# Gated depthwise-convolution block on eight cores: both convolution groups of a step run back to back, in halves of the same two PSUM banks, with new instruction orders

## What was changed

From step 8 on (`MERGED = 8`, so from unit 10) the two units of a step run directly one after the other on TensorE. The even unit writes the first half of both banks of `p_c` and the odd unit the second half; only the even one waits for the reads of the pair before it. `silu_block` of the even unit waits until both units are through. Since `p_norm` shares its place with the odd unit, `sum_squares` waits one unit further. The last two units, rather than two of the last three, have the banks of `p_a`. The lists of all engines are put in another order, ahead of the loop, in it and behind it; the work in them stays the same. The core of the diff, cut (ahead of the loop and behind it all lists are reordered in the same manner):

```diff
@@ -18,6 +18,7 @@
+MERGED = 8
@@ -65,10 +66,15 @@
-    SPARE = UNITS_OF_CONV - 3
+    FIRST_UNIT = 2 * MERGED - 6
+    SPARE = UNITS_OF_CONV - 2
 
     def conv_bank(u, t):
-        return (p_a if u >= SPARE and u % 2 else p_c)[:, t, 0:TB]
+        at = TB if u >= FIRST_UNIT and u % 2 else 0
+        return (p_a if u >= SPARE else p_c)[:, t, at:at + TB]
+
+    def units_read(m):
+        return 2 * m - 11 if m >= MERGED + 3 else 2 * m - 12
...
@@ SyncE, the loop
-            for s in range(8, 30):
+            for s in range(MERGED, 30):
+                load(s + 4)
+                store(s - 6, 1)
                 gather_ms(s + 3)
-                load(s + 4)
                 move_z(*((s - 3, 0) if s % 2 == 0 else (s - 4, 1)))
+                store(s - 5, 0)
                 move_z(*((s - 4, 1) if s % 2 == 0 else (s - 3, 0)))
                 send_rinv(s + 3)
-                store(s - 6, 1)
-                store(s - 5, 0)
+                move_y(s + 1)
                 spread_rinv(s + 3)
-                move_y(s + 1)
...
@@ GpSimd, the loop
-            for s in range(8, 30):
+            for s in range(MERGED, 30):
                 s1_low(s - 5)
                 z0_low(s - 5)
+                block_low(s)
                 normalise(s + 2)
                 inverse_rms(s + 3)
-                block_low(s)
                 xn_low(s + 2)
...
@@ ScalarE
-                act.wait_ge(blk_ready, u + 1)
+                act.wait_ge(blk_ready, u + 2 if u >= FIRST_UNIT and u % 2 == 0 else u + 1)
...
-            for s in range(8, 30):
+            for s in range(MERGED, 30):
+                half_up(s, 1)
                 square(s + 3)
                 s1_high(s - 5)
+                silu_block(2 * s - 6)
+                silu_block(2 * s - 5)
                 z0_high(s - 5)
-                silu_block(2 * s - 6)
-                half_up(s, 1)
                 tanh(s + 1, 0, 0)
+                first_tap(s - 2)
+                block_high(s)
+                tanh(s + 1, 0, 1)
                 mean_squares(s + 3)
-                first_tap(s - 2)
-                tanh(s + 1, 0, 1)
-                silu_taps(s - 3)
-                silu_block(2 * s - 5)
-                block_high(s)
-                xn_high(s + 2)
                 tanh(s + 1, 1, 0)
                 half_up(s + 1, 0)
+                silu_taps(s - 3)
                 tanh(s + 1, 1, 1)
+                xn_high(s + 2)
...
@@ VectorE, the loop
-            for s in range(8, 30):
+            for s in range(MERGED, 30):
                 gate1(s)
                 tap(s - 2, 0)
...
                 tap(s - 2, 5)
+                tap(s - 2, 6)
                 add_residual(s - 5, 1)
-                tap(s - 2, 6)
                 tap(s - 2, 7)
...
@@ TensorE
                 if m >= 6:
-                    pe.wait_ge(zb_ready, TILES * (2 * m - 12) + 1)
+                    pe.wait_ge(zb_ready, TILES * units_read(m) + 1)
...
-                elif u >= 1:
-                    pe.wait_ge(zb_ready, TILES * (u if u < SPARE else u - 1))
-                if u < SPARE:
+                elif u <= FIRST_UNIT or u % 2 == 0:
+                    if u >= 1:
+                        pe.wait_ge(zb_ready, TILES * u)
                     pe.wait_ge(ms_read, min((u + 11) // 2, FRONTS - 1) - DIRECT + 1)
...
                 elif n >= ROWS * (PAIRS - 1):
-                    pe.wait_ge(zb_ready, TILES * (UNITS_OF_CONV - 1))
+                    pe.wait_ge(zb_ready, TILES * SPARE)
...
-            for s in range(8, 30):
+            for s in range(MERGED, 30):
+                conv(2 * s - 6)
+                conv(2 * s - 5)
                 project_z0(s - 6, 1)
-                conv(2 * s - 6)
+                project_b(s + 1, 0, 0)
                 project_a(s, 1)
-                project_b(s + 1, 0, 0)
                 sum_squares(s + 3)
+                project_b(s + 1, 0, 1)
                 project_s1(s - 5, 0)
-                project_b(s + 1, 0, 1)
-                conv(2 * s - 5)
                 project_z0(s - 5, 0)
                 project_b(s + 1, 1, 0)
                 project_a(s + 1, 0)
+                project_b(s + 1, 1, 1)
                 project_s1(s - 5, 1)
-                project_b(s + 1, 1, 1)
+            project_z0(PAIRS - 8, 1)
             conv(UNITS_OF_CONV - 10)
-            project_z0(PAIRS - 8, 1)
+            conv(UNITS_OF_CONV - 9)
...
             conv(UNITS_OF_CONV - 8)
+            conv(UNITS_OF_CONV - 7)
...
+            conv(UNITS_OF_CONV - 6)
             conv(UNITS_OF_CONV - 5)
...
             conv(UNITS_OF_CONV - 4)
             conv(UNITS_OF_CONV - 3)
...
+            conv(UNITS_OF_CONV - 2)
             conv(UNITS_OF_CONV - 1)
```

More of the change, by code:

```diff
@@ L309, in _ @@
             load(3)
+            load(6)
+            gather_ms(2)
             load(5)
-            gather_ms(2)
             send_rinv(2)
@@ L314, in _ @@
             spread_rinv(2)
-            move_y(0)
             gather_ms(4)
             send_rinv(3)
-            load(6)
+            move_y(0)
             spread_rinv(3)
             gather_ms(5)
+            load(9)
             send_rinv(4)
             move_y(1)
+            load(8)
             spread_rinv(4)
+            send_rinv(5)
             move_y(2)
-            send_rinv(5)
+            spread_rinv(5)
             load(7)
-            load_wout()
-            spread_rinv(5)
             move_y(3)
             gather_ms(6)
-            load(8)
             send_rinv(6)
+            move_z(0, 0)
+            move_y(4)
+            gather_ms(7)
             spread_rinv(6)
[L334 to L337, removed]
             move_z(1, 0)
@@ L347, in _ @@
             spread_rinv(8)
-            load(10)
[L349 to L356, removed]
+            move_z(3, 0)
+            move_y(6)
+            gather_ms(9)
+            store(1, 0)
+            store(0, 1)
+            move_z(2, 1)
+            send_rinv(9)
+            load(10)
+            move_y(7)
             spread_rinv(9)
-            move_y(7)
             gather_ms(10)
-            store(1, 1)
             load(11)
             move_z(3, 1)
+            store(2, 0)
+            store(1, 1)
             send_rinv(10)
-            store(2, 0)
+            move_y(8)
             spread_rinv(10)
             move_z(4, 0)
-            move_y(8)
-            for s in range(8, 30):
+            for s in range(MERGED, 30):
+                load(s + 4)
+                store(s - 6, 1)
                 gather_ms(s + 3)
-                load(s + 4)
                 move_z(*((s - 3, 0) if s % 2 == 0 else (s - 4, 1)))
+                store(s - 5, 0)
                 move_z(*((s - 4, 1) if s % 2 == 0 else (s - 3, 0)))
                 send_rinv(s + 3)
-                store(s - 6, 1)
-                store(s - 5, 0)
+                move_y(s + 1)
                 spread_rinv(s + 3)
-                move_y(s + 1)
             move_z(PAIRS - 5, 0)
+            move_z(PAIRS - 6, 1)
+            store(PAIRS - 8, 1)
             store(PAIRS - 7, 0)
-            store(PAIRS - 8, 1)
-            move_z(PAIRS - 6, 1)
+            move_y(PAIRS - 1)
             move_z(PAIRS - 5, 1)
-            move_y(PAIRS - 1)
+            move_z(PAIRS - 4, 0)
             store(PAIRS - 6, 0)
-            move_z(PAIRS - 4, 0)
+            store(PAIRS - 7, 1)
             move_y(PAIRS)
             move_z(PAIRS - 3, 0)
+            move_z(PAIRS - 4, 1)
             store(PAIRS - 5, 0)
-            move_z(PAIRS - 4, 1)
             move_z(PAIRS - 3, 1)
@@ L501, in _ @@
             s1_low(0)
+            inverse_rms(7)
+            block_low(4)
             normalise(6)
-            inverse_rms(7)
+            z0_low(0)
             xn_low(6)
-            block_low(4)
+            inverse_rms(8)
             s1_low(1)
-            z0_low(0)
             normalise(7)
-            inverse_rms(8)
+            z0_low(1)
             block_low(5)
-            z0_low(1)
             xn_low(7)
+            s1_low(2)
             normalise(8)
             inverse_rms(9)
-            s1_low(2)
             block_low(6)
@@ L672, in _ @@
             half_up(0, 0)
+            tanh(0, 1, 1)
             square(5)
-            tanh(0, 1, 1)
             tanh(1, 0, 0)
             half_up(0, 1)
+            mean_squares(5)
             tanh(1, 0, 1)
+            xn_high(2)
             half_up(1, 0)
-            xn_high(2)
-            mean_squares(5)
+            tanh(1, 1, 0)
             block_high(0)
-            tanh(1, 1, 0)
             tanh(1, 1, 1)
+            tanh(2, 0, 0)
             half_up(1, 1)
-            first_tap(0)
-            tanh(2, 0, 0)
             tanh(2, 0, 1)
             half_up(2, 0)
+            first_tap(0)
+            tanh(2, 1, 0)
             block_high(1)
+            tanh(2, 1, 1)
             xn_high(3)
-            tanh(2, 1, 0)
-            tanh(2, 1, 1)
+            square(6)
             half_up(2, 1)
             tanh(3, 0, 0)
-            square(6)
             tanh(3, 0, 1)
```

(149 more changed lines are left out.)

113 lines of the change are left out of this document (51 added, 62 removed).

## What the kernel has to compute

```python
# x: (4, 128, 128, 512); H = 256; w_in: (512, 128); w_dw: (256, 1, 3, 3); w_out: (128, 256)
ms = jnp.mean(jnp.square(x), axis=1, keepdims=True)
y = x * jax.lax.rsqrt(ms + EPS) * g[None, :, None, None]
ab = jnp.einsum('oc,bcft->boft', w_in, y) + b_in[None, :, None, None]
a, b = (ab[:, :H], ab[:, H:])
y = a * jax.nn.sigmoid(b)
y = lax.conv_general_dilated(y, w_dw, window_strides=(1, 1),
        padding=[(1, 1), (2, 0)], feature_group_count=H) + b_dw[None, :, None, None]
y = jax.nn.silu(y)
out = x + jnp.einsum('co,boft->bcft', w_out, y) + b_out[None, :, None, None]
```

## Where the time went without the edit

| | |
|---|---|
| median of 3 runs | 507.33 us (505.8 to 509.05) |
| profiled execution, its own time | 508.1 us |
| its span on the slowest core | 506.3 us (all cores 502.3 to 506.3) |
| TensorE (PE) busy | 475.8 us, 94% |
| VectorE (DVE) busy | 471.5 us, 93% |
| ScalarE (ACT) busy | 437.8 us, 86% |
| GpSimd (POOL) busy | 413.6 us, 82% |
| granted TensorE clock, mean of each core | 0.989 to 1.000 |
| chain of work that ended last | PE 79%, DMA 6%, POOL 5%, ACT 4% |

### Its profile

One profiled execution on the slowest core, in us unless ns is written; L12 is line 12 of the kernel. 1 busy time (PEld: TensorE's weight loads), 2 busy tenths in 40 slices (PEclk: granted clock), 3 DMA queues, 4 the chain that ended last, 5 costly groups with the idle time before them and its releaser, 6 DMA issues.

```text
span 506.3 us, 10477 instructions; the slowest of 8 cores (502.3 to 506.3 us)
## 1 busy us (share of the span) xinstructions
PE 475.8 (94%) x3738; PEld 360.5 (71%) x3738; DVE 471.5 (93%) x472; ACT 437.8 (86%) x587; POOL 413.6 (82%) x204
## 2 busy tenths in 40 slices
PE   3876898999999999999999998999999999999886
PEld 3344676777877777777877776778777777778672
DVE  4679998999999999999999998999999999989996
ACT  3488997999999999999999989999999999977741
POOL 2528788879999999999999979999999998975550
PEclk9999999999999999999999999999999999999999
DMA  8255465566578667767787786657667666544445
GB/s 223 75 168 139 125 164 127 170 144 188 172 210 192 180 195 191 173 193 167 193 208 163 191 174 171 192 165 195 166 210 192 192 175 187 138 128 119 96 107 205
DMA packets 66959, 85.61 MB, mean 169 GB/s; under 512 B 16860, under 2 KB 50396, under 8 KB 66908
## 3 DMA queue, kind: packets, MB, share of 16 engines
q1 hardware_dynamic: 66300, 84.31, 62.1%
q10 hardware_dynamic: 608, 0.64, 0.5%
HBM read 33.80 MB, written 16.90 MB: 100 GB/s over the span
## 4 chain that ended last, share of the span: by engine, by line
PE 79%; DMA 6%; POOL 5%; ACT 4%; issue 3%; SPq 2%; DVE 1%; POOLq 0%; ACTq 0%
PE p_c L1248 27%; PE p_b L1166 16%; PE p_a L1166 15%; PE p_o L1292 8%; PE p_o L1277 8%; PE p_c L1179 3%; DMA xr<-x 2%; POOL yb_lo L460 2%; DMA ms_sb<-ms_row 1%; DMA z<-rinv_dram 1%; POOL xn L445 1%; ACT zb L609 1%; ACT sig L573 1%; SPq L295 1%; PE p_tap L1196 1%
## 5 line engine op out<-in xcount | busy, mean ns | idle before, releaser
L987 DVE SCALAR_TENSOR_TENSOR p_tap<-y,par,p_tap 128x1024 f32<-128x1024 f32 (+1 forms) x244 | 290.4, 1198 | 9.5 <-ACT p_tap L620 4.9
L1248 PE MATMUL p_c<-yb_hi,block_lo 64*128 64x256 f32 x744 | 111.8, 295 | 4.0 <-POOL yb_lo L460 4.0
L1248 PE MATMUL p_c<-yb_hi,block_hi 64*128 64x256 f32 x744 | 105.6, 278 | 0.0
L1248 PE MATMUL p_c<-yb_lo,block_hi 64*128 64x256 f32 x744 | 105.5, 278 | 0.0
L573 ACT ACTIVATE sig<-p_b,bin_half 128x512 f32<-128x512 f32 x123 | 84.0, 683 | 11.2 <-PE p_b L1166 9.0
L1248 PEld LDWEIGHTS p_c<-yb_hi,block_lo 64*128 64x128 f32 x744 | 70.8, 185 | 26.6 <-issue 21.0
L460 POOL TENSOR_TENSOR yb_lo<-yb,yb_hi 128x1024 fp32r<-128x1024 f32 x32 | 70.5, 2202 | 16.8 <-ACT yb_hi L589 16.5
L476 POOL TENSOR_TENSOR z_lo<-z,z_hi 128x1024 fp32r<-128x1024 f32 x30 | 72.0, 2398 | 12.4 <-ACT z_hi L657 12.4
L468 POOL TENSOR_TENSOR s_lo<-s,s_hi 128x1024 fp32r<-128x1024 f32 x30 | 72.3, 2409 | 11.8 <-ACT s_hi L640 11.8
L445 POOL TENSOR_TENSOR xn<-xr,rinv_b 128x1024 f32<-128x1024 f32 x29 | 70.0, 2412 | 8.4 <-DMA rinv_b<-rinv_dram 8.0
L581 ACT ACTIVATE sig<-sig,half 128x1024 f32<-128x1024 f32 (+1 forms) x66 | 75.1, 1138 | 0.3
(11 more groups left out here) (125 smaller groups left out, 932.8 us busy)
## 6 DMA issues: line engine op xcount, KB each, us to landing
yb<-y SPq DMA_DIRECT2D x132, 128.0 KB, 4.3
xr<-x SPq DMA_DIRECT2D x32, 512.0 KB, 5.3
out<-xr SPq DMA_DIRECT2D x64, 256.0 KB, 2.8
rinv_b<-rinv_dram SPq DMA_DIRECT2D x30, 512.0 KB, 5.7
z<-zb SPq DMA_DIRECT2D x240, 64.0 KB, 2.5
y<-zb SPq DMA_DIRECT2D x12, 64.0 KB, 2.3
z<-rinv_dram SPq DMA_DIRECT2D x1, 512.0 KB, 6.5
ms_sb<-ms_row SPq DMA_DIRECT2D x31, 4.0 KB
```

The source lines that it names most:

```text
L987: last = nc.vector.scalar_tensor_tensor(out=after[:, r:r + n, :], in0=y1[:, at:at + n, kw:kw + T], scalar=wdw[:, kh * KW + kw:kh * KW + kw ...
L1248: last = nc.tensor.matmul(conv_bank(u, t), w[rows, g, dp, dj, :], v[rows, (QUAD * k + dp) % BLOCK_SLOTS, g, dj:dj + TB], start=i == 0, sto ...
```

## Expected

TensorE was taken to bound the loop at 14.23 us a step; with VectorE becoming as tight, 22 steps would each save 0.18 to 0.28 us, 4 to 6 us in all, giving 502.0 us, 8 times in 10 between 496.5 and 508.5.

## Timing with the edit

Change in run time: +1.9%.

The changed kernel takes 516.85 us (median of 6 runs, 512.5 to 519.75) against 506.57 us for the kernel before (6 runs, 504.93 to 509.05). The ratio is 1.0189, with a 95% interval of 1.0125 to 1.0254: slower, where 502.0 us had been forecast and 508.5 us was the upper end of the range. The runs also differ more among themselves, and so do the cores within one.

A forecast was written before the change was run, and what follows sets the result against it.

The forecast's parts named there:

- one visit: TensorE going into the convolution's matmuls and out again, once less per loop step; entering and leaving cost about 0.40 us.
- the form of 64 partitions: TensorE's mode for the convolution's matmuls; entering and leaving it was put at about 0.40 us beyond the matmuls.
- TensorE's whole saving: 24 x 0.40 = 9.6 us over loop and end, all on the path; TensorE's step 13.83 us instead of 14.23.
- the busy shares of VectorE (13.96 us) and ScalarE (13.62 us): Their busy time per 14.23 us loop step, expected to hold the new step near 13.95 to 14.05 us.
- The other side: Slower case: TensorE waits 0.6 us per loop step for ScalarE, about 513 us; slower by over 1% had chance 0.12.
- ScalarE's four reads: ScalarE's reads of the merged pair in the loop, now together, ahead of sum_squares and the tanh freeing project_b's bank.
- the late tanh: ScalarE's tanh freeing project_b's single bank, behind the pair's reads; if late, TensorE waits 0.6 us per step.

## Review

### Why the prediction was wrong

**Right: what one visit costs.** The forecast took 0.40 us for entering and leaving the form of 64 partitions, once less in each of 22 steps. After the change two units cost 5.18 us, with 0.40 us over once. TensorE's list is shorter by that.

**Wrong, and the step that failed: what bounds the step afterwards.** The forecast put TensorE's whole saving on the path, took the busy shares of VectorE (13.96 us) and ScalarE (13.62 us) as floors under the new step and set it at 13.95 to 14.05 us. Busy time leaves out waits that an order builds in. In the changed order ScalarE's list takes 13.33 us, and between two tanh of project_b it stands 0.76 us in every step, because the three matmuls between them write the only bank. That is 14.09 us, and a core that nothing disturbed took 312.9 us for the 22 steps of the loop (14.2 us each), against 312.4 to 312.6 before. The mean step of all cores was 14.5 us. So the 22 x 0.40 = 8.8 us of TensorE's list are given back on ScalarE's side even in the best case. With project_z0 (three matmuls) put between the two units, the pair ended 1.1 us later and the step grew by 1.0 us, to 15.1: nothing was absorbed. And with the spread of the norm factor halved, moving the tanh that frees this bank ahead of ScalarE's copy of yb (the convolution's input) gave steps of 14.4 us with GpSimd waiting 0.93 us in each, and no gain in time. Several rings (circles of waits through several engines) lie close together, and VectorE, which the forecast named, is in none of those found here.

**The main cause of the measured loss: SyncE's list and its DMAs have become part of rings that have to close in every step.** The new orders put ScalarE's copy of yb ahead of mean_squares, which starts SyncE's next round, and ahead of the tanh that frees the bank of project_b. Before, mean_squares stood first, so the same round had two steps, as core 4 shows:

```profile
268.75 0.47 ACT L597 ACTIVATE ms_row<-p_c,eps 128x256 f32<-128x256 f32 x1
...
279.32 2.55 SPq L283 DMA_DIRECT2D yb<-y  x4
...
287.67 1.06 ACT L589 ACTIVATE yb_hi<-yb 128x1024 fp32r<-128x1024 f32 x1
...
297.28 0.47 ACT L597 ACTIVATE ms_row<-p_c,eps 128x256 f32<-128x256 f32 x1
```

Now SyncE issues a gather, eight moves of z, a store, a send and four moves of y, one behind the other at about 0.6 us, within one step. Read off the timelines, the last move of y begins 9.7 to 10.0 us after the end of mean_squares, lands 2.1 us later, and from ScalarE's copy to the end of the next mean_squares are 2.0 us: as an estimate from these medians 13.8 to 14.2 us of a step of 14.1. In the kernel before the same sum is 25.7 to 26.7 us of two steps (28.4). So before, a late issue was absorbed: with two stores issued for 2.47 us in place of 0.91 the steps around stayed at 14.2 and 14.3 us.

```profile
263.07 0.91 SPq L303 DMA_DIRECT2D out<-xr  x2
...
390.56 2.47 SPq L303 DMA_DIRECT2D out<-xr  x2
```

Now it goes through. In the longest step of one core (17.4 us) a store issued for 1.69 us in place of 0.58, and a move of y that landed 1.2 us later than usual, made ScalarE wait 1.49 us for yb and TensorE 1.54 us for the tanh, and the granted clock then was 0.52 for 3.5 us. The run that shows this cause left out four of the eight moves of z per step and reordered no list: it took 509.7 us with 505.9 before on its chip, where the changed kernel had 515.3 with 506.0 on another. That is 3.8 us too slow in place of 9.3. The sum above was 12.7 us there. Leaving the moves out also takes 256 KB of traffic per step away. Halving the spread takes as many bytes away and no issue, and gave 1.9 us, so the issues are likely the larger part, but the two were not fully told apart. In neither trace of the changed kernel did an engine wait for a move of z itself, 130 to 430 us.

**The other of these rings: the norm factor.** Its spread now stands behind the moves of y in SyncE's list. In the unmerged kernel that place alone cost 6 to 12 us, with GpSimd waiting 25.5 to 36.5 us for it. How much of the loss it is differs between the traces. In the first one it is the larger part on the cores with loops of 321.3 and 323.6 us: GpSimd waited 13.0 and 16.8 us there for the factor, and ScalarE none and 0.5 us for yb (130 to 430 us). On the core with the shortest loop (315.0 us) GpSimd waited 4.5 us. In a repeat of the changed kernel on another chip the wait was 0.6 to 6.1 us, and there ScalarE's wait for yb, up to 4.2 us, goes with the long steps. The spread landed later in the first trace, on the core of the longest loop 6.6 us after its issue against 5.3 in the repeat. Halving it on that other chip gave back 1.9 us; what that would give on the first was not measured.

**Why it shows at full size.** The time is that of the slowest of eight cores. Before, their spans lie within 4 us (502.3 to 506.3); after, within 12 (505.1 to 517.4), as late issues and landings come on each core at other steps. The forecast took one step length for all.

**The other side was named but priced low.** The forecast had ScalarE's four reads and the late tanh as the strongest way to a slower kernel, with 0.6 us of waits per step and 513 us. The tanh was in part right: its bank makes ScalarE stand 0.76 us in every step. But where TensorE waited for it, the four reads were not what made it late: in the 17.4 us step it was the copy of yb, and with it SyncE and its DMAs, which the forecast did not follow at all.

**What stays open.** How the 10.3 us of the first measurement divide between the two rings is not known. About 3.8 us remain with the moves of z left out; its two slowest cores had waits of 5.4 and 6.8 us for the norm factor, and whether halving its spread as well would take them was not tried. Why single issues take 1 us or more longer, and why the spread lands at other times on other chips, was not found either. The Trainium skill ("Perfetto Trace Analysis", DMA Instruction — HWDGE) says that the reported time of such an issue includes waiting for the lock of a shared block; the rows show 1.69 us in place of 0.58 but not what was waited for. What merging would be worth with an order that keeps SyncE's slack is open, as the kernel before with nothing but the merging in its loop took 552.75 us, spoilt by a wait of 2.8 us per step of its own.

### What to carry to other kernels

Where all engines are over 80% busy, a saving on the bounding one is worth only the distance to the next ring of waits: add up, for each engine, its list from start to start with the waits that its order cannot avoid (a single bank between a producer and a consumer is one), and follow the rings through the DMA queue's own list as well. An instruction that waits for a DMA should stand neither ahead of the one that frees a buffer of the bounding engine nor ahead of the one that starts the next round of DMAs. On several cores leave slack in any ring with DMA issues in it (single ones came 1 to 1.5 us late here), as the time is that of the core with the most of them.

### What the runs showed of the hardware that was not expected

One pause of TensorE cost its clock as well, and others as long did not. After 1.54 us of waiting, with only 0.46 us busy between 163.50 and 165.50, the granted clock was 0.52 from 165.50 to 169.00 us, so 1.2 GHz for nearly all of it, and matmuls of 512 columns followed each other at 0.43 us in place of 0.23. From 165.51 to 169.15 us nine of them cost 1.6 us more, as much as the pause itself. In the same run, core 1:

```profile
163.37 0.47 PE L1172 MATMUL p_b<-xn_hi,win_lo 128*128 128x512 f32 x1 [1.82 <-ACT sig L579]
...
163.40:167.00 3.60, 3.60 (x17) 2.69 (x17) 3.53 (x3) 2.85 (x4) 3.60 (x2) 1.00 0.68 224
```

After this pause of 1.82 us the granted clock stayed at 1.00, and so it did after one of 1.92 us on core 4 in the first trace. In the kernel before the loop was at 1.00 on all cores.

The DMA issues of SyncE were not of one length, in neither kernel: most stores took 0.4 to 0.6 us, single ones 1.3 to 2.1. Four moves of y took 2.5 us as a rule and up to 3.90 in the repeat of the changed kernel and 3.95 in the kernel before.
